# ScalarE's queue in a recurrent convolution kernel: joint copies and exponentials moved within a slot

## The chip, the cores and the metric

The kernel runs on one core of a Trainium2 chip. The metric is the device time of one execution in microseconds. Before the change the median of three runs is 2022.85 us (2019.47 to 2024.12).

The engines of a core have queues of their own and work in order, each on its queue: TensorE (PE, matmuls), VectorE (DVE), ScalarE (ACT), GpSimd (POOL) and SyncE (SP, which only issues DMAs here). They wait for each other by semaphores. An instruction that waits holds up all that stands behind it on its engine.

## The reference

32 images of 128 channels and 28 x 28 pixels go through 8 layers. Each layer is a 3 x 3 convolution from 128 to 128 channels, a bias and a rectification; then a small recurrent cell (two linear layers and a gate, on channel means) and attention over the image's earlier layers:

```
x = relu(conv(x, conv_w[idx]) + conv_b[idx])
seq = x.mean((-2, -1))
nh, nc = dsu(seq, ht, ct)                 # the cell; ht, ct = nh, nc
if idx != 0:                              # hx, cx = h and c of image 0
    k = k * dsu(k, hx, cx).h              # keys of the layers so far
    v = v * dsu(v.mean((-2, -1)), hx, cx).h   # values: whole images
q = x.mean((-2, -1))
w = softmax(q . k / sqrt(128))            # one weight for each earlier layer
x = x + sum_t w[t] * v[t];  k, v = append(k, q), append(v, x)
```

In keys' and values' updates the state of image 0 is used for all images. So image 0 ("the leader") has to be ahead of the others ("followers"). The result is the last layer's x.

## The kernel before

**Tasks and slots.** One convolution of one image (a task) is the work of one slot; 256 tasks lie in 264 slots in an order that a planner writes out before the program is built. The leader's tasks come every fifth slot at the start (slots 0, 5, ..., 35); after slot 35 all tasks are followers'. Later layers of an image follow at least five slots after the one before, so the work of several images is interleaved. Each engine's program is a function `step(slot)`, called for each slot in turn; it names the current task (`cur`, slot n), the one before (`prev`), the next (`near`) and those two and three slots back (`behind`, `behind3`).

**The convolution.** Even and odd columns are combined so that a convolution takes 12 instead of 18 products over half-width planes (4 terms by 3 tap rows instead of 2 halves by 9 taps); with the three parts below that makes 36 matmuls a slot. There are two "middle" terms (sums and differences of neighbouring columns) and two "end" terms. float32 products are made of three parts: rounded weight times rounded term, weight's rest times rounded term, rounded weight times term's rest. So each term tile comes as a rounded one (`mid_hi`, `end_hi`) and a rest (`mid_lo`, `end_lo`).

- VectorE forms the middle terms (`form_middle`, L1014 and L1015) two slots ahead and the end terms (`form_end`, L1021) one slot ahead; ScalarE adds the edges (`form_edges`, L864).
- ScalarE rounds: `round_middle` (L775) and `round_end`, which writes `end_hi` (L872) and the negation of the unrounded terms to `end_lo` (L873). One semaphore, `end_rounded`, is raised by the negation, so for both.
- GpSimd subtracts for `mid_lo` (`rest`, L1200, twice per task). It finishes `end_lo` by a DMA that adds `end_terms` (`add_end`, L1213), after `end_rounded`. In most slots it holds the next task's first subtraction until VectorE has made the attention factors of the task two slots back (`gated`).
- TensorE's order in a slot is: `begin` (3 matmuls, waits for the pair of banks and for the rounded middle terms and their rest), the scores of the task two slots back (L628), `begin_others` (6), `ends(prev)` (18 on the rounded end terms in two parts and 6 on `end_lo`, all L577), then `middle_sum(cur)` (9), which waits until ScalarE has copied the first product (`copy_first`, L840).
- ScalarE rectifies the result (`relu`, L885), which also sums the pixels, and copies that sum to a wide query and to the state (`make_query`, L895 and L897).

**Attention.** In the slot two after the task TensorE makes the scores, VectorE their maximum (`maximum`, L1036), ScalarE the exponentials and their sum (`exponentials`, L845, two records each), VectorE the factors (`make_factors`, L1042 to L1048) and the weighted sums over the earlier layers (`attend`, L1061, one instruction of about 1.03 us per earlier layer, parted over two slots). Three pairs of banks of PSUM go round, and the first part of a task's sums sets its pair free.

**Quads.** Keys' and values' updates of four consecutive slots' followers are done together in slots 1, 5, 9, ... (62 quads). One slot ahead ScalarE copies the leader's hidden state and candidates of each member's layer to joint tiles (`joint_copies`, L810 and L811, two copies of about 0.2 us for each of 2 to 4 members). In the quad's slot TensorE multiplies (`joint_first`, L671, which waits for the query), ScalarE rectifies (`joint_relu`, L819), TensorE multiplies again (`joint_second`, L683), ScalarE takes the tanh (L828), GpSimd combines (L1173 to L1179), ScalarE takes another tanh (L834), and GpSimd multiplies the state (L1191 and L1193). Scores of the quad's members wait for that.

**ScalarE's order.** What is moved stands in its `step` below. `alone` is true where no leader is two or three slots back, so in all slots after 38 and in most before. `SCRATCH_FREE` is 23: until then exponentials come later in the slot.

Of the kernel before, what the change touches and what calls it, by code (L numbers as in the profile page):

```python
# [20 lines left out]
DEPTH = 2  # L21
# [185 lines left out]
QUADS = {}  # L207
# [11 lines left out]
def done_by(slot):  # L219

    return sum(t.n <= slot for t in TASKS)


def conv_seq_kernel(nc, x, conv_w, conv_b, ih_w1, ih_b1, ih_w2, ih_b2, hh_w1, hh_b1, hh_w2, hh_b2, out):
    f32, f32r = mybir.dt.float32, mybir.dt.float32r
    ALU, ACT, AX = mybir.AluOpType, mybir.ActivationFunctionType, mybir.AxisListType

    with ExitStack() as ctx:
        def sb(name, shape, dt=f32):
            return ctx.enter_context(nc.sbuf_tensor(name, shape, dt))  # L230

        def sem(name):
            return ctx.enter_context(nc.semaphore(name))
# [13 lines left out]
        end_terms = [sb(f"end_terms{b}", [128, 2, PLANE]) for b in range(DEPTH)]  # L247
        end_hi = [sb(f"end_hi{b}", [128, 2, PLANE], f32r) for b in range(2)]
        end_lo = [sb(f"end_lo{b}", [128, 2, PLANE], f32r) for b in range(2)]
# [86 lines left out]
        end_rounded = sem("end_rounded")  # L336
# [94 lines left out]
        def some(eng, signal, count):  # L431
            if count > 0:
                eng.wait_ge(signal, count)
# [8 lines left out]
        def leader(slot, ago):  # L442
            t = AT.get(slot - ago)
            return t if t is not None and t.leads else None

        def follower(slot, ago):
            t = AT.get(slot - ago)
            return t if t is not None and not t.leads else None
# [292 lines left out]
        def _(act):  # L741
# [36 lines left out]
            def hidden_state(m):  # L778
                act.wait_ge(hh_mm, m + 1)
                nc.scalar.activation(hidden[R:2 * R, m, :], hh_ps[R:2 * R, :], ACT.Relu,  # L780
                                     bias=b1[R:2 * R, :]).then_inc(hh_relu, 1)
# [8 lines left out]
            def own_tanh(kind, t):  # L790
                d, cols = own(kind, t), own_cols(kind, t)
                act.wait_ge(own_gates_mm, d + 1)
                some(act, own_link, 2 * d)
                nc.scalar.activation(gates[:, 0:GATES, cols], gate_ps[:, :, cols], ACT.Tanh).then_inc(own_tanh_done, 1)
# [7 lines left out]
            def joint_copies(quad):  # L802

                some(act, joint_gates_mm, quad.index - 1)
                some(act, joint_done, quad.index - 1)
                for t in quad.members:
                    m, cols, n = t.layer + 1, quad.cols[t], 2 * t.layer
                    act.wait_ge(hh_relu, m + 1)
                    act.wait_ge(seq_done, m)
                    nc.scalar.activation(joint_hidden[R:2 * R, quad.half, cols], hidden[R:2 * R, m, 0:n], ACT.Copy)  # L810
                    nc.scalar.activation(joint_gates[:, quad.half, GATES, cols], gates[:, GATES + m, 0:n],  # L811
                                         ACT.Copy).then_inc(joint_copied, 1)
# [29 lines left out]
            def exponentials(t):  # L842
                l, b = t.layer, t.attending % 2
                act.wait_ge(max_ready, t.attending + 1)
                nc.scalar.activation(weights[:, b, 0:l], score_ps[:, 0:l], ACT.Exp, bias=neg_max[:, b, :],  # L845
                                     accum_out=weights[:, b, l:l + 1]).then_inc(exp_ready, 1)
# [19 lines left out]
            def round_end(t):  # L866

                some(act, conv_done, done_by(t.n - 2))
                act.wait_ge(end_formed, t.number + 1)
                act.wait_ge(edges_formed, t.number + 1)  # L870
                terms = end_terms[t.n % DEPTH][:, :, :]
                nc.scalar.activation(end_hi[t.n % 2][:, :, :], terms, ACT.Copy)  # L872
                nc.scalar.activation(end_lo[t.n % 2][:, :, :], terms, ACT.Copy, scale=-1.0).then_inc(end_rounded, 1)  # L873

            def relu(t):

# [22 lines left out]
            def step(slot):  # L899
                cur, prev, near, quad = AT.get(slot), AT.get(slot - 1), AT.get(slot + 1), QUADS.get(slot)  # L900
                lead, lead3, behind = leader(slot, 2), leader(slot, 3), follower(slot, 2)
                updates = lead3 is not None and lead3.layer > 0
                late = cur is not None and cur.late
                if updates:
                    own_tanh("upd", lead3)
                if quad:
                    joint_relu(quad)
                alone = not lead and not updates
                if alone and cur is not None:
                    round_end(cur)  # L910
                if behind and behind.layer and slot > SCRATCH_FREE:
                    exponentials(behind)
                if lead:
                    own_relu("seq", lead)
                if updates:
                    own_cells("upd", lead3)
                if not alone and cur is not None:
                    round_end(cur)
                if late:
                    round_middle(cur)  # L920
                elif cur is not None:
                    copy_first(cur)
                if quad:
                    joint_tanh(quad)
                if lead:
                    own_tanh("seq", lead)
                if near is not None and not near.late:
                    round_middle(near)
                if round_in(slot - 2) is not None:
                    round_weights(round_in(slot - 2))  # L930
                if quad:
                    joint_cells(quad)
                if lead:
                    own_cells("seq", lead)
                if behind and behind.layer and slot <= SCRATCH_FREE:
                    exponentials(behind)
                if lead:
                    hidden_state(lead.layer + 1)
                    if lead.layer:
                        own_relu("upd", lead)  # L940
                if slot == 0:
                    setup()
                    hidden_state(0)
                if prev is not None:
                    relu(prev)
                if late:
                    copy_first(cur)
                if prev is not None:
                    make_query(prev)
                if QUADS.get(slot + 1):  # L950
                    joint_copies(QUADS[slot + 1])
                if near is not None:
                    form_edges(near)
                if updates:
                    exponentials(lead3)
                if round_in(slot) is not None:
                    prepare(round_in(slot))
# [8 lines left out]
            for slot in range(SLOTS):  # L966
                step(slot)
# [299 lines left out]
```

## Time and profile before

| | |
|---|---|
| median of three runs | 2022.85 us |
| the profiled execution's own time | 2024.24 us |
| its span, first to last instruction | 2022.4 us |
| mean granted TensorE clock | 0.972 |
| TensorE busy (matmuls) | 1847.1 us, 91% |
| VectorE busy | 1755.4 us, 87% |
| ScalarE busy | 1333.2 us, 66% |
| GpSimd busy | 970.4 us, 48% |
| the chain that ended last, by engine | PE 51%, DVE 30%, issue 7%, ACT 6%, POOL 5%, DMA 1% |

The profile is of one execution. "Busy" is the time in which an engine had a compute instruction at work; DMA issues and waits aren't in it. The chain is followed back from the last instruction, at each step to what released it or to the instruction before it on its engine. "Issue" is time in which the engine waited for nothing that the profile shows. Times in rows are microseconds from the span's start; L12 is line 12 of the kernel; PE is a matmul and PEld the load of its weights.

### The profile page before, as it was taken

Reading aid. Unit: us, or ns where it says so; the run is one execution under the profiler, and the core shown is the slowest. Engines: PE = TensorE matmul, PEld = TensorE weight load, DVE = VectorE, ACT = ScalarE, POOL = GpSimd, SP = SyncE. Lnnn points to the kernel's source line nnn. Section 1 sums busy time; section 2 is a strip of 40 time slices with the busy share of each in tenths; the row PEclk is TensorE's granted clock in tenths of the full one; section 3 lists DMA queues with packets and bytes.
Section 4 is the critical chain, followed back from the end, with each engine's and each line's share of the span. In section 5 each row is a group of like instructions: output and inputs, shape, how many; then the busy total and the mean of one; then the engine's idle time right before and its main releaser. Section 6 shows DMA issues by size and latency. Waiting matters only on the chain.

```text
span 2022.4 us, 34727 instructions
## 1 busy us (share of the span) xinstructions
PE 1847.1 (91%) x10709; PEld 1775.4 (88%) x10709; DVE 1755.4 (87%) x3155; ACT 1333.2 (66%) x3496; POOL 970.4 (48%) x1550
## 2 busy tenths in 40 slices
PE   7988986889999999999999999999999999999975
PEld 7888885788999889998999999999999999988875
DVE  5577776898899988889999999999999987889999
ACT  5766653556766667767667767766677667767653
POOL 3444552444544545554555455445554545545432
PEclk8999987899999999999999999999999999999987
DMA  7765552466666667666666676666666766666643
GB/s 220 227 193 153 154 127 84 119 167 181 174 172 183 178 155 192 179 170 175 180 178 177 177 186 179 178 181 180 177 177 177 186 188 177 167 172 164 154 136 92
DMA packets 86441, 343.18 MB, mean 170 GB/s; under 512 B 10410, under 2 KB 10484, under 8 KB 86260
## 3 DMA queue, kind: packets, MB, share of 16 engines
q1 hardware_dynamic: 49396, 238.19, 35.3%
q0 software_dynamic: 36864, 102.78, 27.6%
q8 instruction: 89, 1.46, 0.3%
q14 instruction: 92, 0.75, 0.1%
HBM read 219.03 MB, written 19.14 MB: 118 GB/s over the span
## 4 chain that ended last, share of the span: by engine, by line
PE 51%; DVE 30%; issue 7%; ACT 6%; POOL 5%; DMA 1%; ACTq 0%; DVEq 0%; SPq 0%; POOLq 0%
PE banks L577 48%; DVE hist_all L1061 11%; DVE banks L1061 6%; DVE mid_terms L1014 2%; DVE end_terms L1021 2%; DVE mid_terms L1015 2%; DVE banks L994 2%; ACT end_lo L873 1%; PE banks L683 1%; POOL mid_lo L1200 1%; ACT end_hi L872 1%; PE banks L628 1%; DVE factors L1044 1%; DMA x_in<-in_x 1%; ACT joint_hidden L810 1%
## 5 line engine op out<-in xcount | busy, mean ns | idle before, releaser
L1200 POOL TENSOR_TENSOR mid_lo<-mid_terms,mid_hi 128x392 fp32r<-128x392 f32 x512 | 547.3, 1087 | 317.5 <-DVE factors L1044 243.8
L577 PE MATMUL banks<-mid_hi,w_hi 128*128 128x378 f32 (+1 forms) x1536 | 561.3, 365 | 103.8 <-DVE hist_all L1061 69.6
L577 PE MATMUL banks<-end_hi,end_weight 128*128 128x378 f32 (+1 forms) x3072 | 599.7, 345 | 13.8 <-DVE banks L994 13.0
L577 PEld LDWEIGHTS banks<-end_hi,end_weight 128*128 128x128 f32 x3072 | 546.1, 192 | 22.8 <-issue 21.5
L1213 POOL DMA_DIRECT2D end_lo<-end_terms x256 | 228.0, 891 | 665.4 <-ACT end_lo L873 652.9
L577 PE MATMUL banks<-mid_lo,w_hi 128*128 128x378 f32 (+1 forms) x1536 | 525.2, 342 | 0.0
L577 PE MATMUL banks<-mid_hi,w_lo 128*128 128x378 f32 (+1 forms) x1536 | 524.9, 342 | 0.0
L577 PEld LDWEIGHTS banks<-mid_hi,w_hi 128*128 128x128 f32 x1536 | 295.3, 192 | 133.4 <-DVE hist_all L1061 94.4
L1061 DVE SCALAR_TENSOR_TENSOR hist_all<-hist_all,factors 128x784 f32<-128x784 f32 x360 | 385.7, 1072 | 3.6
L885 ACT ACTIVATE banks<-banks,conv_bias 128x784 f32<-128x784 f32 x217 | 192.4, 887 | 278.4 <-PE banks L577 276.9
L1061 DVE SCALAR_TENSOR_TENSOR banks<-hist_all,factors,banks 128x784 f32<-128x784 f32 x319 | 330.9, 1037 | 5.8
L577 PE MATMUL banks<-end_lo,end_weight 128*128 128x378 f32 (+1 forms) x1536 | 311.9, 338 | 0.5 <-DMA end_lo<-end_terms 0.5
L577 PEld LDWEIGHTS banks<-mid_hi,w_lo 128*128 128x128 f32 x1536 | 295.4, 192 | 0.0
L577 PEld LDWEIGHTS banks<-mid_lo,w_hi 128*128 128x128 f32 x1536 | 295.0, 192 | 0.0
L577 PEld LDWEIGHTS banks<-end_lo,end_weight 128*128 128x128 f32 x1536 | 274.9, 190 | 0.8 <-DMA end_lo<-end_terms 0.8
L872 ACT ACTIVATE end_hi<-end_terms 128x784 fp32r<-128x784 f32 x256 | 219.6, 858 | 29.4 <-DVE end_terms L1021 8.8
L994 DVE TENSOR_TENSOR banks<-first_product,banks 128x392 f32<-128x392 f32 x256 | 144.6, 565 | 105.4 <-PE banks L577 104.6
L1061 DVE SCALAR_TENSOR_TENSOR hist_all<-hist_all,factors,banks 128x784 f32<-128x784 f32 x217 | 223.7, 1031 | 6.6
L775 ACT ACTIVATE mid_hi<-mid_terms 128x784 fp32r<-128x784 f32 x256 | 219.1, 857 | 4.6 <-PE banks L577 3.3
L873 ACT ACTIVATE end_lo<-end_terms 128x784 fp32r<-128x784 f32 x256 | 215.9, 843 | 0.0
L1021 DVE TENSOR_TENSOR end_terms<-hist_all 128x728 f32<-128x728 f32 x224 | 210.7, 940 | 0.5 <-DMA end_lo<-end_terms 0.5
L1014 DVE TENSOR_TENSOR mid_terms<-hist_all 128x392 f32<-128x392 f32 x224 | 162.1, 724 | 1.6 <-POOL mid_lo L1200 0.9
(94 smaller groups left out, 1760.9 us busy)
## 6 DMA issues: line engine op xcount, KB each, us to landing
end_weight<-end_weights SPq DMA_DIRECT2D x256, 768.0 KB, 4.3
end_lo<-end_terms POOLq DMA_DIRECT2D x256, 392.0 KB, 4.0
x_in<-in_x SPq DMA_DIRECT2D x32, 392.0 KB, 4.2
out<-hist_all SPq DMA_DIRECT2D x32, 392.0 KB, 5.5
end_weights<-hist_all SPq DMA_DIRECT2D x8, 768.0 KB, 4.0
hist_all<-in_L_conv_conv_w SPq DMA_DIRECT2D x8, 576.0 KB, 4.7
hist_all<-in_L_conv_ih_w SPq DMA_DIRECT2D x1, 48.0 KB
hist_all<-in_L_conv_hh_w SPq DMA_DIRECT2D x1, 48.0 KB
```

The lines of the kernel that those rows point to most:

```text
L577: mm = nc.tensor.matmul(bank[:, o0 * HALF:o1 * HALF], w[:, row, :], terms[:, (o0 + row - 1) * HALF:(o1 + row - 1) * HALF], start=fresh and ...
L775: nc.scalar.activation(mid_hi[t.n % 2][:, :, :], mid_terms[t.n % 2][:, :, :], ACT.Copy).then_inc(mid_rounded, 1)
L872: nc.scalar.activation(end_hi[t.n % 2][:, :, :], terms, ACT.Copy)
L873: nc.scalar.activation(end_lo[t.n % 2][:, :, :], terms, ACT.Copy, scale=-1.0).then_inc(end_rounded, 1)
L885: nc.scalar.activation(dst, both_banks(t), ACT.Relu, bias=conv_bias[:, l:l + 1], accum_out=state[:, t.image, 0, l:l + 1]).then_inc(relu_do ...
L994: nc.vector.tensor_tensor(diff_bank(t), first_product[:, :], sum_bank(t), ALU.subtract).then_inc(seeded, 1)
L1014: nc.vector.tensor_tensor(rows[:, 0], even, odd, ALU.add)
L1015: nc.vector.tensor_tensor(rows[:, 1], odd, even, ALU.subtract).then_inc(mid_formed, 1)
L1021: nc.vector.tensor_tensor(view(end_terms[t.n % DEPTH][:, :, :], 0, [[PLANE + 1, 2], [HALF, H], [1, HALF - 1]]), view(both, 1, [[PLANE - 1, ...
L1061: ins = nc.vector.scalar_tensor_tensor(dst, planes(layer_of(t, u)), factors[:, b, u:u + 1], acc, ALU.mult, ALU.add)
L1200: nc.gpsimd.tensor_tensor(mid_lo[t.n % 2][:, m, :], mid_terms[t.n % 2][:, m, :], mid_hi[t.n % 2][:, m, :].bitcast(f32), ALU.subtract).then ...
L1213: nc.gpsimd.dma_start(end_lo[t.n % 2][:, :, :], end_terms[t.n % DEPTH][:, :, :], accum_op=ALU.add).then_inc(end_rested, 16)
```

## The change

Two edits in ScalarE's queue. First, the copies for the next slot's quad are issued ahead of the rectification of the task before, not behind its query. Second, `round_end` is parted: it now only rounds, and `negate_end` writes the negation and raises `end_rounded`. Where `alone` is true, the exponentials of the task two slots back come between the two; elsewhere the negation follows the rounding directly, as it did. No instruction is added or removed, and no other engine's program is touched.

```diff
-                terms = end_terms[t.n % DEPTH][:, :, :]
-                nc.scalar.activation(end_hi[t.n % 2][:, :, :], terms, ACT.Copy)
-                nc.scalar.activation(end_lo[t.n % 2][:, :, :], terms, ACT.Copy, scale=-1.0).then_inc(end_rounded, 1)
+                nc.scalar.activation(end_hi[t.n % 2][:, :, :], end_terms[t.n % DEPTH][:, :, :], ACT.Copy)
+
+            def negate_end(t):
+
+                nc.scalar.activation(end_lo[t.n % 2][:, :, :], end_terms[t.n % DEPTH][:, :, :], ACT.Copy,
+                                     scale=-1.0).then_inc(end_rounded, 1)
...
                     round_end(cur)
                 if behind and behind.layer and slot > SCRATCH_FREE:
                     exponentials(behind)
+                if alone and cur is not None:
+                    negate_end(cur)
...
                 if not alone and cur is not None:
                     round_end(cur)
+                    negate_end(cur)
...
+                if QUADS.get(slot + 1):
+                    joint_copies(QUADS[slot + 1])
                 if prev is not None:
                     relu(prev)
                 if late:
                     copy_first(cur)
                 if prev is not None:
                     make_query(prev)
-                if QUADS.get(slot + 1):
-                    joint_copies(QUADS[slot + 1])
                 if near is not None:
                     form_edges(near)
```

## Rows read from the trace of the kernel before

**Rows 1.** Busy by stretch, three periods of 8 slots: PE, PEld, DVE, ACT, POOL.

```profile
982.17:1040.03 57.86, 55.24 (x330) 53.56 (x329) 54.18 (x94) 40.50 (x105) 29.12 (x47) 1.00 0.67 179
...
sum 173.36, PE 165.75 PEld 160.73 DVE 162.07 ACT 121.57 POOL 88.27; mean PE 55.25 PEld 53.58 DVE 54.02 ACT 40.52 POOL 29.42
```

**Rows 2.** Waits over the span: who waited for whom, us in total, times, longest.

```profile
ACT weights L845 <- DVE neg_max L1036: 145.8, 92, 3.3
...
PE banks L577 <- DVE hist_all L1061: 69.6, 67, 4.8
...
DVE inv_sum L1042 <- ACT weights L845: 55.0, 54, 2.6
...
PE banks L628 <- POOL state L1193: 18.0, 17, 2.0
...
PE banks L577 <- ACT first_product L840: 10.1, 8, 2.9
```

**Rows 3.** Timeline, ScalarE, slots 120 and 121. Columns: start, us, instruction, times, [idle before].

```profile
982.17 0.89 ACT L885 ACTIVATE banks<-banks,conv_bias 128x784 f32<-128x784 f32 x1 [1.77 <-PE banks L577]
...
983.63 0.21 ACT L810 ACTIVATE joint_hidden<-hidden 32x8 f32<-32x8 f32 x1
...
985.21 0.21 ACT L811 ACTIVATE joint_gates<-gates 128x6 f32<-128x6 f32 x1
...
985.73 0.86 ACT L872 ACTIVATE end_hi<-end_terms 128x784 fp32r<-128x784 f32 x1
986.49 0.84 ACT L873 ACTIVATE end_lo<-end_terms 128x784 fp32r<-128x784 f32 x1
987.24 0.25 ACT L845 ACTIVATE weights<-banks,neg_max 128x7 f32<-128x7 f32 x1
```

**Rows 4.** Timeline, VectorE, slot 121.

```profile
984.95 0.17 DVE L1036 TENSOR_REDUCE neg_max<-banks 128x1 f32<-128x7 f32 x1 [0.32 <-PE banks L628]
...
987.61 0.17 DVE L1042 RECIPROCAL inv_sum<-weights 128x1 f32<-128x1 f32 x1 [1.68 <-ACT weights L845]
```

**Rows 5.** Timeline, TensorE, slots 121 to 123.

```profile
983.64 0.42 PE L671 MATMUL banks<-state,w 128*32 128x8 f32 x8
...
992.38 0.45 PE L577 MATMUL banks<-mid_hi,w_hi 128*128 128x392 f32 x1 [0.83 <-DVE hist_all L1061]
...
1001.11 0.44 PE L577 MATMUL banks<-mid_hi,w_hi 128*128 128x392 f32 x1 [1.34 <-DVE hist_all L1061]
```

**Rows 6.** Timeline, VectorE and GpSimd, end of slot 121.

```profile
992.24 1.46 DVE L1014 TENSOR_TENSOR mid_terms<-hist_all 128x392 f32<-128x392 f32 x1
992.25 1.03 POOL L1200 TENSOR_TENSOR mid_lo<-mid_terms,mid_hi 128x392 fp32r<-128x392 f32 x1
...
993.62 0.55 DVE L1015 TENSOR_TENSOR mid_terms<-hist_all 128x392 f32<-128x392 f32 x1
```

**Rows 7.** Chain that ended last, in order of time, around slot 61.

```profile
541.30 0.21 ACT joint_hidden L810
...
550.46 0.36 PE banks L628 x2
```

**Rows 8.** Waits from 500 to 980 us.

```profile
DVE inv_sum L1042 <- ACT weights L845: 11.5, 14, 1.7
```

**Rows 9.** Timeline, ScalarE, the rectification ahead of the quad of slot 229.

```profile
1760.64 0.89 ACT L885 ACTIVATE banks<-banks,conv_bias 128x784 f32<-128x784 f32 x1 [1.33 <-PE banks L577]
```

**Rows 10.** Timeline, ScalarE and TensorE, slot 122.

```profile
995.96 0.49 ACT L840 ACTIVATE first_product<-banks 128x392 f32<-128x392 f32 x1
...
998.03 0.34 PE L577 MATMUL banks<-mid_hi,w_hi 128*128 128x392 f32 x1
...
998.23 0.89 ACT L885 ACTIVATE banks<-banks,conv_bias 128x784 f32<-128x784 f32 x1 [1.03 <-PE banks L577]
```

**Rows 11.** DMA issues, us to landing; timeline, TensorE, end_lo in slot 123.

```profile
end_lo<-end_terms POOLq DMA_DIRECT2D x256, 392.0 KB, 4.0
...
1005.10 1.21 PE L577 MATMUL banks<-end_lo,end_weight 128*128 128x392 f32 x6
```

## The prediction, written before the changed kernel was run

> **What bounds the kernel now.** The span is 2022.4 us, of an execution of 2024.24 us. From slot 121 to slot 216 the trace repeats every 8 slots, 57.8 us each, at full granted clock; such a period holds 55.25 us of TensorE work and 54.02 us of VectorE work on average [rows 1]. So TensorE is the bound with 2.54 us of idle per period, and VectorE is so close behind that it sets the pace over part of each period. The waits over the whole span [rows 2] say whose lateness TensorE's idle time is: 69.6 us for VectorE's attention sums (L1061, which free a pair of banks), 18.0 us in 17 waits for GpSimd's new state (L1193), and 10.1 us for ScalarE's copy of the first product. One step upstream, VectorE stood 55.0 us, in 54 waits, for ScalarE's exponentials (L845), and ScalarE stood 145.8 us, in 92 waits, for VectorE's maximum. Both sit where the change is.
>
> **Where the copies cost.** Slot 121 opens such a period [rows 3]. ScalarE is idle 1.77 us until TensorE ends the convolution, rectifies at 982.17, then runs eight joint copies from 983.63 to 985.42, so 1.79 us, and only then the end terms: rounding at 985.73, negation at 986.49, exponentials at 987.24. The maximum that these exponentials need ended at 985.12 [rows 4]. VectorE waits 1.68 us for them and starts again at 987.61. I counted such waits on VectorE's timeline: 20 of at least 1.26 us, 12 of them in slots 121 to 209, once per period, each 1.67 or 1.68. From 987.61 VectorE then has no idle time until 1014.8, and TensorE catches up with it and waits for it: 0.83 us at 992.38 and 1.34 us at 1001.11 are the two largest pieces [rows 5].
>
> **The copies moved.** They go into the 1.77 us of idle ahead of the rectification. No wait is new in the steady part, since what they read was written slots earlier; they are pushed past nothing but the rectification and the query, and no DMA goes with them. Everything behind the old place starts up to 1.77 us earlier: edges, joint rectification, rounding. The joint rectification must still wait for TensorE's products, which run right after the query, from 983.64 for 0.42 us [rows 5]; so rounding starts near 984.4 instead of 985.73.
>
> **The exponentials between rounding and negation.** They need not wait for a negation of 0.75 us (987.24 less 986.49). Together: rounding 984.4 to 985.2, exponentials from about 985.2, done near 985.6, against 987.57 now. VectorE is ready at 985.93 (987.61 less 1.68). Its whole wait of 1.67 goes. What is late next is TensorE itself: VectorE can't gain more on it than the 2.54 us of a period.
>
> **What the shift does to a collision.** At 992.24 VectorE's L1014 took 1.46 us while GpSimd's subtraction L1200 started at 992.25 and took 1.03; its twin L1015, alone at 993.62, took 0.55, so this meeting costs 0.9 [rows 6]. After the change VectorE comes here 1.67 earlier. GpSimd's row of work hangs on the negation, which comes 1.77 earlier by the copies and 0.43 to 0.45 later by the exponentials, so only 0.9 to 1.3 earlier. VectorE's two sums would then run just ahead of that subtraction and lose nothing. But in slot 123 the same reckoning makes a meeting some 0.4 worse. I take 2.0 us per period, near the bare 1.67. Bounds: 0.8, if a meeting comes in (1.67 less 0.9), and 2.5, all of TensorE's idle. Over 12 periods: **24 us**, between 10 and 30.
>
> The row shows one engine's instruction drawn out by the whole length of the other's. The Trainium skill (SBUF — State Buffer, section "SBUF: two separate sides") says that a VectorE operation with two SBUF inputs and a GpSimd operation lock each other out for a whole instruction, the one that starts first winning. By that rule it is the order of the two starts that counts, and the sum would be 2.5 per period where VectorE comes first and 0.8 where GpSimd does; by a sharing of bandwidth every overlap would cost a little, and it would stay at 1.67.
>
> **Quads whose state is late.** In irregular stretches TensorE's scores wait for GpSimd's state. The chain of waits there begins at a copy (541.30) and goes through rounding, negation, GpSimd's issue and its state updates to TensorE at 550.46 [rows 7]. Copies gone (up to 1.79 earlier) and exponentials put ahead of the negation (0.45 later) leave 1.3 us; the 17 waits are 1.06 us each. They should mostly go: **14 us** of 18.0, with 8 as the lower bound, for quads whose idle time ahead of the rectification is 1.33.
>
> **VectorE elsewhere.** From 500 to 980 us VectorE waits 11.5 us in 14 waits for exponentials [rows 8]. TensorE's waits for L1061 outside the twelve periods are 69.6 less 12 x (0.83 + 1.34), 43.6 us, mostly early and in the tail, where few slots change order. I take **6 us**, between 0 and 15.
>
> **What it costs.** First, where idle time ahead of the rectification is shorter than the copies, they delay it, its query, and TensorE's joint products that wait for the query. Comparing the two in all 62 quads, 15 fall short, by 9.4 us together: 1.3 each in slots 9, 13 and 21, and 0.45 to 0.50 late in the run, as where idle is 1.33 [rows 9]. In the early ones the copies stood right behind the rectification and something is given back. I take 5 us, between 2 and 9.4. Second, in the 92 slots where the maximum comes late the negation now stands behind that wait, and the copy of the first product, the rounding of the middle terms and GpSimd's DMA issue come 0.75 later. In slot 122 ScalarE's idle time ahead of the next rectification is 1.03 and takes that up; the copy ends at 996.45, and TensorE needs it at 998.03 [rows 10]. GpSimd's DMA would be issued near 997, landing in 4.0 us, and TensorE uses end_lo at 1005.10 [rows 11]; GpSimd's next subtraction waits for the factors longer than that issue takes. So nothing, but for slots where the copy of the first product ends within 0.1 us of TensorE's need. I found four (25, 30, 35, 255), 3 us; upper bound 8 waits [rows 2] x 0.75, 6 us.
>
> **Sum.** 24 + 14 + 6 - 5 - 3 = 36 us. Against the profiled execution's own 2024.24 us, which is 1.4 above the median of 2022.85, that is 1988.2, or about **1987 us** on the median's footing. All ends in favour: 30 + 18 + 15 - 2 = 61, 1962 us. All against: 10 + 8 + 0 - 9.4 - 6 = 3 us, 2020 us. The likeliest case alone covers 1975 to 1998.
>
> **Rivals.**
> *All of TensorE's idle goes* (0.13): VectorE's drawn-out sums at the period's start get out of GpSimd's way too. For it: the reckoning at 992.24. Against: slot 123, and VectorE would have to be busy 54.0 of 55.3 us. 1962 us.
> *VectorE is the bound after all* (0.15): the wait for exponentials goes, but meetings with GpSimd take back half, and periods give 0.8. For it: VectorE's 54.02 in 57.8 us, and GpSimd moving less far than VectorE. 10 + 14 - 8 = 16 us, 2007 us.
> *The cover isn't there* (0.05): copies ahead of the rectification wake it late in every quad, and what the copies gave is lost, as 62 x 0.3 = 19 us on the joint products; 36 - 19 - 14 leaves 3: 2020 us. Against it: in slot 121 1.77 of idle against 1.79 of copies.
> *Slower* (0.05): the negation behind the late exponentials moves GpSimd's DMA issue, and its two subtractions behind it, onto VectorE's middle sums. Place: the 92 slots with a late maximum; price 0.85 to 0.9 each, if VectorE sets the pace there. It decides from 42 such new meetings on (36 / 0.87); with 70 the time is 2024 + 61 - 36, 2048 us. Against it: GpSimd's subtractions in slots 122 and 123 are held by the factors, not by the issue.
>
> **Chances.** Likeliest 0.62, rivals 0.13, 0.15, 0.05, 0.05. About 0.2% is what a measurement of this kernel can tell from no change, so 2019 to 2027 is "same". Faster 0.90, same 0.05, slower 0.05. Range 1966 to 2010: it takes in the half gain and leaves out the last two rivals and part of the first.
>
> **What would show it.** In quad slots ScalarE's rectification follows a copy with no idle time, and no copy stands behind the query. VectorE's wait for exponentials falls from 55 us to under 25, TensorE's for GpSimd's state from 18.0 to under 6. A period takes about 55.8 us instead of 57.8, with TensorE's work still 55.25. ScalarE's wait for the maximum moves from behind the negation to ahead of it and stays above 145 us. Wrong, if the periods stay at 57 us or longer with VectorE's wait gone (then its meetings with GpSimd grew: more executions of L1014 and L1015 above 1.2 us), or if TensorE's joint products L671 begin to wait for the query.

## The result and the profile after

The changed kernel takes 2004.59 us (median of four runs, 2001.41 to 2007.2), against 2022.86 us in the same comparison. The ratio is 0.9912, with a 95% interval of 0.9893 to 0.993, so 18 us faster (14 to 22). The forecast was 36 us: right in sign and inside the range, and twice too large. The profiled execution took 2004.08 us, with a granted TensorE clock of 0.967.

The page of the changed kernel: span, busy time of each engine, and the chain that ended last by engine.

```profile
span 2002.3 us, 34727 instructions
...
PE 1848.0 (92%) x10709; PEld 1780.9 (89%) x10709; DVE 1765.5 (88%) x3155; ACT 1336.6 (67%) x3496; POOL 986.6 (49%) x1550
...
PE 47%; DVE 33%; issue 8%; POOL 5%; ACT 5%; DMA 1%; DVEq 0%; ACTq 0%; SPq 0%; POOLq 0%
```

The same instructions ran in 20 us less, though VectorE and GpSimd were busy 10 and 16 us longer in them; VectorE's share of the chain rose from 30 to 33%. (Lines behind ScalarE's step have moved in the new file: VectorE's L1014 is L1020, L1021 is L1027, L1061 is L1067; GpSimd's L1200 is L1206, L1213 is L1219, L1193 is L1199.)

Who waited for whom over the span (us in total, times, longest), to be read against [rows 2]:

```profile
POOL end_lo L1219 <- ACT end_lo L875: 843.0, 237, 18.6
ACT weights L845 <- DVE neg_max L1042: 234.6, 165, 4.8
...
PE banks L577 <- DVE hist_all L1067: 51.4, 50, 5.5
...
DVE mid_terms L1020 <- POOL mid_lo L1206: 17.6, 14, 3.5
...
PE banks L628 <- POOL state L1199: 12.4, 17, 2.1
DVE inv_sum L1048 <- ACT weights L845: 12.0, 8, 2.6
```

What was meant to go is mostly gone: VectorE's wait for exponentials fell from 55.0 to 12.0 us, and TensorE's for VectorE's sums from 69.6 to 51.4. TensorE's wait for GpSimd's state fell only from 18.0 to 12.4, where under 6 was forecast. Three rows grew. GpSimd stands 843.0 us for the negation, where it stood 652.9; its subtractions' waits for the attention factors, which used to hide such lateness, shrank from 243.8 to 69.3 us. VectorE now waits 17.6 us in 14 waits for GpSimd's subtraction, where it waited 5.0 in 2. And ScalarE waits for the maximum in 165 slots instead of 92, for the rounding ends earlier and the negation no longer fills the time.

Busy time of two periods of 8 slots, first and mean, against [rows 1] (columns PE, PEld, DVE, ACT, POOL):

```profile
978.25:1034.68 56.43, 55.08 (x329) 53.58 (x329) 53.96 (x95) 40.69 (x106) 30.47 (x47) 1.00 0.68 183
...
sum 112.89, PE 110.34 PEld 107.32 DVE 108.03 ACT 81.39 POOL 61.27; mean PE 55.17 PEld 53.66 DVE 54.02 ACT 40.70 POOL 30.64
```

A period is 56.4 us instead of 57.8 here, and 56.6 as a mean over eleven; 55.8 was forecast. TensorE's work in it is 55.2 as before.

The slot ahead of the period's first quad and the quad's slot, TensorE's last product of the convolution and ScalarE (timeline: start, us, instruction), against [rows 3]:

```profile
975.94 1.22 PE L577 MATMUL banks<-end_lo,end_weight 128*128 128x392 f32 x6
...
978.13 0.21 ACT L811 ACTIVATE joint_gates<-gates 128x6 f32<-128x6 f32 x1
978.25 0.87 ACT L888 ACTIVATE banks<-banks,conv_bias 128x784 f32<-128x784 f32 x1
...
979.97 0.86 ACT L871 ACTIVATE end_hi<-end_terms 128x784 fp32r<-128x784 f32 x1
980.73 0.25 ACT L845 ACTIVATE weights<-banks,neg_max 128x7 f32<-128x7 f32 x1
```

The rectification now follows the copies without idle time, and rounding starts 1.72 us after it instead of 3.56. But the rectification itself is late. TensorE had ended the convolution at 977.16 (975.94 and 1.22), and a rectification that waits for nothing else starts 0.04 us after that; this one starts 1.09 after it, since ScalarE is still at the copies. So rounding comes 2.81 us after the convolution's end, where it came 3.60 after it before (985.73 less 982.13, the end of the convolution then): 0.79 earlier and not 1.3. The exponentials follow the rounding. VectorE and TensorE, against [rows 4] and [rows 5]:

```profile
981.22 0.15 DVE L1048 RECIPROCAL inv_sum<-weights 128x1 f32<-128x1 f32 x1
...
985.85 0.56 DVE L1020 TENSOR_TENSOR mid_terms<-hist_all 128x392 f32<-128x392 f32 x1
986.32 0.56 DVE L1021 TENSOR_TENSOR mid_terms<-hist_all 128x392 f32<-128x392 f32 x1
...
987.41 1.84 DVE L1067 SCALAR_TENSOR_TENSOR hist_all<-hist_all,factors 128x784 f32<-128x784 f32 x1
```

```profile
987.58 0.36 PE L628 MATMUL banks<-state,query_wide 128*128 128x4 f32 x2 [0.23 <-POOL state L1199]
...
994.77 0.45 PE L577 MATMUL banks<-mid_hi,w_hi 128*128 128x392 f32 x1 [0.95 <-DVE hist_all L1067]
```

`inv_sum` at 981.22 has no idle time in front: the 1.68 us are gone. The two sums at 985.85 and 986.32 take 0.56 each, so the meeting of [rows 6] is gone too, as was reckoned. But GpSimd's subtraction now starts at 987.40:

```profile
987.40 1.02 POOL L1206 TENSOR_TENSOR mid_lo<-mid_terms,mid_hi 128x392 fp32r<-128x392 f32 x1
```

and VectorE's next sum, which started 0.01 us later, took 1.84 us instead of 1.03. (The kernel split_if_early below has this meeting too, with 1.71 us, so it is no part of what the change loses against it.) TensorE's wait for VectorE, 0.83 and 1.34 us in the period before, is now 0.95 once, and a short wait for GpSimd's state is new.

### The profile page after: what moved, and what is told of

Read it like the earlier page. It is cut to its first block, busy times and chain, and to the rows that moved or that the text cites. A ratio compares the mean times of both kernels' runs of the same rounds, so it can differ in the third digit from the quotient of the medians.

```text
span 2002.3 us, 34727 instructions
## 1 busy us (share of the span) xinstructions
PE 1848.0 (92%) x10709; PEld 1780.9 (89%) x10709; DVE 1765.5 (88%) x3155; ACT 1336.6 (67%) x3496; POOL 986.6 (49%) x1550
## 3 DMA queue, kind: packets, MB, share of 16 engines
q8 instruction: 89, 1.46, 0.3%
## 4 chain that ended last, share of the span: by engine, by line
PE 47%; DVE 33%; issue 8%; POOL 5%; ACT 5%; DMA 1%; DVEq 0%; ACTq 0%; SPq 0%; POOLq 0%
PE banks L577 44%; DVE hist_all L1067 11%; DVE banks L1067 8%; DVE end_terms L1027 3%; DVE banks L1000 3%; DVE mid_terms L1020 3%; DVE mid_terms L1021 2%; POOL mid_lo L1206 2%; ACT end_lo L875 1%; PE banks L683 1%; PE banks L628 1%; DVE factors L1050 1%; DMA x_in<-in_x 1%; POOL state L1197 1%; POOL state L1199 1%
## 5 line engine op out<-in xcount | busy, mean ns | idle before, releaser
L1219 POOL DMA_DIRECT2D end_lo<-end_terms x256 | 227.6, 889 | 855.5 <-ACT end_lo L875 843.0
L577 PE MATMUL banks<-mid_hi,w_hi 128*128 128x378 f32 (+1 forms) x1536 | 561.1, 365 | 91.8 <-DVE hist_all L1067 51.4
L1206 POOL TENSOR_TENSOR mid_lo<-mid_terms,mid_hi 128x392 fp32r<-128x392 f32 x512 | 548.8, 1103 | 95.5 <-DVE factors L1050 69.3
L1067 DVE SCALAR_TENSOR_TENSOR hist_all<-hist_all,factors 128x784 f32<-128x784 f32 x360 | 389.7, 1083 | 3.6
L1067 DVE SCALAR_TENSOR_TENSOR banks<-hist_all,factors,banks 128x784 f32<-128x784 f32 x319 | 330.8, 1037 | 5.8
L1067 DVE SCALAR_TENSOR_TENSOR hist_all<-hist_all,factors,banks 128x784 f32<-128x784 f32 x217 | 223.6, 1030 | 6.6
L845 ACT ACTIVATE weights<-banks,neg_max 128x2 f32<-128x2 f32 (+6 forms) x224 | 58.5, 261 | 235.9 <-DVE neg_max L1042 234.6
L1027 DVE TENSOR_TENSOR end_terms<-hist_all 128x728 f32<-128x728 f32 x224 | 210.1, 938 | 5.5 <-DMA end_lo<-end_terms 5.4
```

Source lines behind the costliest of these rows:

```text
L577: mm = nc.tensor.matmul(bank[:, o0 * HALF:o1 * HALF], w[:, row, :], terms[:, (o0 + row - 1) * HALF:(o1 + row - 1) * HALF], start=fresh and ...
L1027: nc.vector.tensor_tensor(view(end_terms[t.n % DEPTH][:, :, :], 0, [[PLANE + 1, 2], [HALF, H], [1, HALF - 1]]), view(both, 1, [[PLANE - 1, ...
L1067: ins = nc.vector.scalar_tensor_tensor(dst, planes(layer_of(t, u)), factors[:, b, u:u + 1], acc, ALU.mult, ALU.add)
L1206: nc.gpsimd.tensor_tensor(mid_lo[t.n % 2][:, m, :], mid_terms[t.n % 2][:, m, :], mid_hi[t.n % 2][:, m, :].bitcast(f32), ALU.subtract).then ...
L1219: nc.gpsimd.dma_start(end_lo[t.n % 2][:, :, :], end_terms[t.n % DEPTH][:, :, :], accum_op=ALU.add).then_inc(end_rested, 16)
```

## Experiments

Twelve kernels were run, each in three rounds beside the kernel before. Ratios are to that kernel; a part per thousand is 2.0 us. Differences between two kernels are taken from their ratios, since not all of them ran in one comparison.

### The two edits apart

```diff
# copies_only: the kernel before, and
+                if QUADS.get(slot + 1):
+                    joint_copies(QUADS[slot + 1])
                 if prev is not None:
                     relu(prev)
...
                     make_query(prev)
-                if QUADS.get(slot + 1):
-                    joint_copies(QUADS[slot + 1])
```

> The joint copies stand ahead of the rectification, the negation stays directly behind the rounding, ahead of the exponentials. Theory A (the negation behind a late maximum gives a part back, by holding up GpSimd in the quads of three members): nothing is held up here, so a period of 8 slots loses no time in its second half; in its first half the exponentials are 0.75 us later than in the changed kernel, so VectorE gains 1.3 of its 1.67 us. Period about 56.5 us or less, early loss up to slot 45 about 5 us as in the changed kernel, and in all 2000 to 2006 us. Rival B (VectorE meets GpSimd whatever moves, and gives back in proportion to what it gains): the period gives 0.8 us, 2010 us.

1983.62 us, 0.9821 (0.9791 to 0.9852): 36 us faster than before, twice the gain of the whole change. Its waits and a period:

```profile
DVE inv_sum L1042 <- ACT weights L845: 26.3, 53, 2.6
...
PE banks L628 <- POOL state L1193: 5.1, 7, 2.0
...
DVE mid_terms L1014 <- POOL mid_lo L1200: 3.8, 1, 3.8
```

```profile
964.57:1020.99 56.42, 54.89 (x330) 53.69 (x329) 54.16 (x95) 40.89 (x107) 29.67 (x47) 1.00 0.70 183
```

Of TensorE's waits for GpSimd's state 5.1 us are left, and VectorE doesn't wait more for the subtraction than before. Theory A of the expectation had the sign, but asked for 2000 us or more; what the split takes away is larger than it said.

```diff
# split_only: the changed kernel, with joint_copies at its old place
-                if QUADS.get(slot + 1):
-                    joint_copies(QUADS[slot + 1])
                 if prev is not None:
                     relu(prev)
...
                     make_query(prev)
+                if QUADS.get(slot + 1):
+                    joint_copies(QUADS[slot + 1])
```

> The exponentials stand between rounding and negation, the joint copies at their old place behind the query. Theory A: the exponentials gain 0.75 us in the first half of each period and the late negation costs up to 1.0 in the second half, so a period stays within 0.5 us of 57.8; the rectifications of the early quads aren't delayed, so there is little loss before slot 45 but 3 us where the copy of the first product is late. 2012 to 2023 us. Rival B: 20 quads by 0.75 us less half, 2015 us, with a period of 57.4.

2026.14 us, 1.0022 (0.9997 to 1.0048): no gain. Its waits:

```profile
PE banks L628 <- POOL state L1199: 37.1, 34, 2.1
...
DVE inv_sum L1048 <- ACT weights L845: 29.6, 28, 2.7
...
DVE mid_terms L1020 <- POOL mid_lo L1206: 17.6, 14, 3.7
```

The exponentials did their part (29.6 us of waiting against 55.0), but TensorE's wait for GpSimd's state doubled, from 18.0 to 37.1. Both theories missed, on the slow side; the split alone is worth nothing or less.

### Where the split hurts

```diff
# split_if_early: the changed kernel, with
+SPLIT = [24, 27, 29, 32, 37, 39, 52, 53, 56, 57, ...]      # 41 slots
...
                     round_end(cur)
+                    if slot not in SPLIT:
+                        negate_end(cur)
...
-                if alone and cur is not None:
+                if alone and cur is not None and slot in SPLIT:
                     negate_end(cur)
```

> Both edits, but the negation stands behind the exponentials only in the 41 slots in which the changed kernel's ScalarE waited no more than 0.1 us for the maximum; elsewhere rounding and negation stay together. Theory A: the give-back of 1.0 us per period goes, so 12 periods by 1.0 us and some of the irregular slots: period 55.4 us, 1990 us (1986 to 1995). Rival B: GpSimd's and VectorE's meetings are what they are, no gain on the changed kernel, 2001 to 2006 us.

1978.95 us, 0.9793 (0.9761 to 0.9826), the lowest median of all. It is 24 us below the changed kernel by the two ratios, and 11 us better than Theory A's 1990. Waits and a period:

```profile
DVE inv_sum L1051 <- ACT weights L846: 16.6, 21, 2.6
...
PE banks L629 <- POOL state L1202: 5.0, 7, 2.1
...
DVE mid_terms L1023 <- POOL mid_lo L1209: 4.1, 1, 4.1
```

```profile
972.61:1028.62 56.01, 54.88 (x330) 53.68 (x329) 53.94 (x95) 40.90 (x106) 30.36 (x47) 1.00 0.69 185
```

Against copies_only, run beside it, it is 6 us faster by ratio (the intervals overlap, so that part isn't certain).

```diff
# split_if_late: the complement of split_if_early
-                    if slot not in SPLIT:
+                    if slot in SPLIT:
...
-                if alone and cur is not None and slot in SPLIT:
+                if alone and cur is not None and slot not in SPLIT:
```

> The complement of split_if_early: copies moved, and the negation stands behind the exponentials only where the maximum came late. If the loss of the changed kernel against split_if_early (some 24 us) is made in just those slots, this kernel has all of it and lacks the small gain of the early slots (5 us): 2005 to 2012 us. If instead the loss came from the mixture of the two, or from the early slots, it stands near copies_only, 1984 us.

2011.72 us, 0.9965 (0.9944 to 0.9985): 35 us slower than split_if_early. So the loss is made in the slots where the maximum is late, and the early slots' gain is missing on top.

```diff
# late_quads_too: split_if_early, and the late quad slots split as well
-                    if slot not in SPLIT:
+                    if slot not in SPLIT and not (quad and slot > 38):
# late_plain_too: split_if_early, and the late slots without a quad split as well
-                    if slot not in SPLIT:
+                    if slot not in SPLIT and (quad or slot < 39):
```

(In both the line behind the exponentials has the complement.)

> split_if_early, with the negation behind the exponentials also in the 31 quad slots after 38 whose maximum came late (so in 31 of 160 late slots). If the loss is made in the quads, where GpSimd's joint work is queued behind the DMA issue: 12 to 20 us slower than split_if_early, 1991 to 1999 us. If it is spread over all late slots: 31 of 160 of 24 us, so 5 us, 1984 us.

> split_if_early with the negation behind the exponentials also in the 129 late slots after 38 that are no quad's. The late quads alone cost 12 us of some 24. If the two parts add up: 12 us slower than split_if_early, 1991 us. By the medians of slot lengths, 0.2 us per period come from slot 122 and 0.3 from slots 127 and 128.

late_quads_too: 1991.23 us, 0.9855 (0.9836 to 0.9873), 12.5 us slower than split_if_early. late_plain_too: 1985.8 us, 0.9816 (0.9788 to 0.9845), 5 us slower where 12 were expected (the interval overlaps that of split_if_early). So 31 quad slots seem to cost more than 129 others, and the parts (17 us) don't make the 24 of both together. In late_quads_too the two rows of the changed kernel are back:

```profile
DVE mid_terms L1023 <- POOL mid_lo L1209: 16.5, 13, 3.5
...
PE banks L629 <- POOL state L1202: 12.0, 13, 2.1
```

### Which engine's lateness it is

```diff
# scalar_later: split_if_early, and in copy_first
+                if t.n > 38 and t.n not in SPLIT:
+                    for _ in range(3):
+                        some(act, idle_done, len(idled))
+                        idled.append(t.n)
+                        nc.scalar.activation(idle_tile[:, :], conv_bias[:, 0:2], ACT.Copy).then_inc(idle_done, 1)
```

> split_if_early, with three tiny chained copies of constants (about 0.7 us together) put into ScalarE's queue ahead of the copy of the first product, in the slots after 38 whose maximum came late. The negation stays early; only what stands behind it on ScalarE comes later, as it does in the changed kernel. If ScalarE's own queue carries the loss (the tanh, the middle rounding and the first product's copy come later): 1998 to 2005 us. If the negation's way through GpSimd carries it: at most 5 us slower than split_if_early, up to 1985 us.

1983.94 us, 0.9821 (0.9795 to 0.9847), 6 us slower than split_if_early (the intervals overlap). With the negation early, what stands behind it in ScalarE's queue can be 0.7 us late for little.

```diff
# gpsimd_waits / gpsimd_until_copy / gpsimd_until_mid: split_if_early, and in add_end, where t.n > 38 and t.n not in SPLIT
+                    pool.wait_ge(exp_ready, behind.attending + 1)
+                    pool.wait_ge(first_copied, t.number + 1)
+                    pool.wait_ge(mid_rounded, near.number + 1)
```

(One of the three lines in each kernel. The first stands only where there are exponentials, so for 157 tasks; the other two, and the copies of scalar_later, for all 183 tasks after slot 38 that are not in SPLIT. So 26 of them are held in which the changed kernel delays nothing.)

> split_if_early, but in the slots after 38 whose maximum came late GpSimd waits for the exponentials before it issues the DMA for end_lo. ScalarE's order is untouched. GpSimd is held 0.75 us less than in the changed kernel. If the hold-up of GpSimd's queue carries the loss: 10 to 20 us slower than split_if_early, 1989 to 1999 us. If ScalarE's own queue carries it: within 4 us of split_if_early.

> split_if_early, but in the 160 slots after 38 whose maximum came late GpSimd waits for ScalarE's copy of the first product before it issues the DMA for end_lo, 0.5 us longer than in gpsimd_waits. ScalarE's order is untouched. In the changed kernel GpSimd was held some 0.75 us beyond the exponentials. If lateness of GpSimd alone carries the loss, and it begins beyond a slack: between 1985 and 2000 us. If only both together carry it: within 4 us of split_if_early (1975 to 1983).

> As gpsimd_until_copy, but GpSimd waits for the rounding of the next middle terms too, some 1.35 us beyond the exponentials, so longer than in the changed kernel. If lateness of GpSimd alone carries the loss it is at least that of the changed kernel: 2000 us or more. If not: 1976 to 1988.

gpsimd_waits: 1980.68 us, 0.9798 (0.9768 to 0.9827): no loss, so the expectation of 10 to 20 us fell. gpsimd_until_copy: 1996.63 us, 0.9869 (0.9846 to 0.9892), 15 us slower than split_if_early. gpsimd_until_mid: 2149.45 us, 1.0621 (1.0596 to 1.0646), 167 us slower. Its waits:

```profile
POOL end_lo L1225 <- ACT mid_hi L776: 683.0, 153, 8.5
...
PE banks L578 <- DVE hist_all L1070: 102.8, 79, 5.5
DVE end_terms L1030 <- DMA end_lo<-end_terms: 85.8, 59, 3.5
```

ScalarE's order is the same in all three. Holding GpSimd until the exponentials are done costs nothing that can be measured, and each further bit costs more than the one before it.

```diff
# both_later: the edits of scalar_later and gpsimd_until_copy together
```

> scalar_later and gpsimd_until_copy together: both queues late as in the changed kernel or a little more, while the negation itself stays early. Every theory in which lateness of the two queues, and not the place of the negation as such, makes the loss, expects the changed kernel's time: 2000 to 2010 us. Under 1990 us the loss would be in something else.

2061.08 us, 1.0192 (1.0161 to 1.0222): 80 us slower than split_if_early. With the negation early in every late slot the loss can be made, and surpassed, by lateness of the two queues alone. The edits cost 6 and 15 us alone, but 80 is not their sum with something added: the three copies also delay the copy of the first product, so GpSimd is held longer here than in gpsimd_until_copy. The traces give how long. In slot 122 and its like, a late slot of each period, GpSimd's DMA issue begins this long after the exponentials' end (median of eleven periods), and the kernel is this much slower than split_if_early:

| kernel | issue after the exponentials, us | slower by, us | of it in the eleven periods, us |
|---|---|---|---|
| gpsimd_waits | 0.54 | 1 | 0.7 |
| gpsimd_until_copy | 0.94 | 15 | 0.4 |
| changed kernel | 1.06 | 24 | 7.9 |
| both_later | 1.50 | 80 | 45.7 |
| gpsimd_until_mid | 1.69 | 167 | 98.7 |

The cost rises with GpSimd's lateness, and the changed kernel stands where that order puts it. But within the periods it loses 7.9 us, and gpsimd_until_copy, held nearly as long, 0.4; so something beside that lateness is at work there (below, "Ahead of a quad").

```diff
# pool_joint_first: the changed kernel, and in GpSimd's step
+                if quad and not lead and not (lead3 and lead3.layer):
+                    joint_begin(quad)
                 if cur is not None:
                     add_end(cur)
...
-                if quad:
+                if quad and (lead or (lead3 and lead3.layer)):
                     joint_begin(quad)
```

> The changed kernel with GpSimd's three joint instructions put ahead of its DMA issue for end_lo in quad slots (all after slot 38). If the issue behind the late negation holds up GpSimd's joint work, that work now starts when the tanh is there, 0.45 us earlier per quad of three members, and a period gives some 0.4 us: 2000 us. If the tanh itself, which stands behind the negation on ScalarE, is what is late, GpSimd gains nothing and the DMA issue comes 1.3 us later: 2004 us, or slower where the landing of end_lo is late.

2084.93 us, 1.0317 (1.0282 to 1.0352): 80 us slower than the changed kernel, far more than expected. One of its waits:

```profile
DVE end_terms L1027 <- DMA end_lo<-end_terms: 71.7, 33, 4.8
```

The DMA for `end_lo` issued behind the joint work lands too late: VectorE can't write the next end terms, and stands for it 71.7 us.

### Where in the run

Each kernel's profiled execution, against the one before: the growth of the time between the starts of the rectifications of the tasks in the slots named, in us. Slots 119 to 207 are eleven periods.

```
slots               0-24   24-43  43-119  119-207  207-257
changed              4.8     1.6   -10.7    -13.0     -3.2
copies_only         -0.4    -2.4   -14.4    -16.1    -11.0
split_only           0.9     3.7     2.1     -7.4      4.1
split_if_early       7.7    -1.6   -17.0    -20.9     -8.3
late_quads_too       0.4    -1.8   -11.1    -19.7     -1.9
late_plain_too       1.4     1.3   -15.8    -18.4     -9.4
gpsimd_until_copy    8.0    -1.4    -8.4    -20.5     -3.9
gpsimd_until_mid     1.4    -3.0    26.5     77.8     20.4
scalar_later         7.6     1.8   -15.8    -20.1     -7.9
both_later          -0.6    -1.3     5.9     24.8      4.4
```

Against split_if_early, late_quads_too and gpsimd_until_copy lose in the same places: 5.9 and 8.6 us in slots 43 to 119, 6.4 and 4.4 in the tail, but only 1.2 and 0.4 in the eleven periods. There the other late slots cost 2.5 us, and both kinds together, in the changed kernel, 7.9: more than the sum.

## Why the forecast was twice too large

**What bounds the kernel: right.** In split_if_early TensorE works 54.9 of 56.0 us of a period; gains came out of its waits for VectorE and GpSimd as said. (The count of long waits for exponentials was short: 27 over the span are of 1.26 us or more, 20 of them after 480 us. No term of the sum uses it.)

**The copies under idle time: right alone, wrong beside the split.** In copies_only the rectification ahead of a quad starts over 0.3 us after the convolution's end in only six quads after slot 38, and the 5 us priced for late rectifications in 15 quads didn't show: copies_only is 2.8 us faster up to slot 43, where most of that lateness lies, and keeps its gain in the tail. In the changed kernel 29 quads after slot 38 have it late, by 26 us together, 1.04 each at the first quad of a period (median). The idle time was spent twice. The copies fill it to 0.02 us (1.77 against 1.79), and in the slot ahead of the quad the negation now waits for the maximum too, so all behind it on ScalarE, the copies last, comes a microsecond later.

**2.0 us per period: right as a size, but not for this kernel.** Over eleven periods split_if_early gains 20.9 us, 1.90 each, copies_only 1.46. The changed kernel gains 13.0, 1.19 each. By the ends of TensorE's convolutions (medians over the periods) split_if_early gains 0.1, 1.45 and 0.4 us in slots 121, 122 and 123 and nothing in the other five; the changed kernel loses 0.2 in slot 121 and gains 1.2 and 0.4 in the next two. So what it lacks inside a period it lacks in the first quad's slot and the one behind it.

**Late states and VectorE elsewhere, 14 + 6: right for the copies.** Outside the periods and from slot 43 on, copies_only gained 25.4 us, the changed kernel 13.9.

**The negation behind a late maximum: this step failed.** I costed it at "nothing", but for 3 us at four copies of the first product. It cost 24 us: changed kernel against split_if_early, whose only difference is that. I had followed the queues in slots 122 and 123, where ScalarE's idle time of 1.03 us takes the lateness up and GpSimd's next subtraction waits for the factors anyway. I did not follow them in two other kinds of slot: the one ahead of a quad, where the copies have taken ScalarE's idle time, and the quad's own, where the joint work stands right behind GpSimd's DMA issue.

*Ahead of a quad.* The chain that ended last in the changed kernel runs through the copies, the late rectification and GpSimd's joint work to TensorE (pieces of it: start, us, what):

```profile
978.13 0.21 ACT joint_gates L811
978.34 0.90 ACT banks L888 x2
...
981.08 0.75 ACT end_lo L875
...
982.25 0.13 POOL end_lo L1219
...
987.29 0.16 POOL state L1199
...
987.58 0.36 PE banks L628 x2
```

TensorE's scores in the quad's slot come 0.26 us later after the convolution's end than in split_if_early, and those of the next slot wait 0.23 us for GpSimd's state, which in split_if_early they don't. In the kernel before, the maximum of such a slot had come before the negation's end, so the slot was not among my 92. That these two make the loss of a period is read from the trace; no kernel holds them apart.

*In a quad's slot.* The second quad slot of the period, in the changed kernel. ScalarE (timeline):

```profile
1010.85 0.26 ACT L845 ACTIVATE weights<-banks,neg_max 128x3 f32<-128x3 f32 x1 [1.43 <-DVE neg_max L1042]
...
1011.11 0.85 ACT L875 ACTIVATE end_lo<-end_terms 128x784 fp32r<-128x784 f32 x1
```

ScalarE waits 1.43 us for the maximum between rounding and negation, again in a slot that was not among the 92. GpSimd:

```profile
1012.34 0.87 POOL L1219 DMA_DIRECT2D end_lo<-end_terms  x1 [4.99 <-ACT end_lo L875]
...
1017.62 0.86 POOL L1199 TENSOR_TENSOR state<-state,factor 128x7 f32<-128x7 f32 x1
1018.45 1.03 POOL L1206 TENSOR_TENSOR mid_lo<-mid_terms,mid_hi 128x392 fp32r<-128x392 f32 x1
```

Its issue comes 5.81 us after the rectification in slot 124 (1006.53), where it came 5.11 after it before. Then its state updates meet VectorE's sums: the last one, on 7 elements, took 0.86 us. In the kernel before, the same update was:

```profile
1022.62 0.20 POOL L1193 TENSOR_TENSOR state<-state,factor 128x7 f32<-128x7 f32 x1
```

VectorE at the same place in the changed kernel, and in the kernel before:

```profile
1017.50 0.92 DVE L1027 TENSOR_TENSOR end_terms<-hist_all 128x728 f32<-128x728 f32 x1
1019.51 0.57 DVE L1020 TENSOR_TENSOR mid_terms<-hist_all 128x392 f32<-128x392 f32 x1 [1.08 <-POOL mid_lo L1206]
1019.99 2.83 DVE L1021 TENSOR_TENSOR mid_terms<-hist_all 128x392 f32<-128x392 f32 x1
```

```profile
1025.39 1.40 DVE L1014 TENSOR_TENSOR mid_terms<-hist_all 128x392 f32<-128x392 f32 x1
1026.72 1.39 DVE L1015 TENSOR_TENSOR mid_terms<-hist_all 128x392 f32<-128x392 f32 x1
```

It has nothing to do until the subtraction has ended and given back the buffer of middle terms (1.08 us of idle), and its second sum then takes 2.83 us. At this place of the period the loss is covered: TensorE waits for nobody from 1008 to 1034 us, and late_quads_too, which has the same scene, keeps split_if_early's period to 0.1 us:

```profile
1010.78 0.57 DVE L1023 TENSOR_TENSOR mid_terms<-hist_all 128x392 f32<-128x392 f32 x1 [1.09 <-POOL mid_lo L1209]
1011.26 2.81 DVE L1024 TENSOR_TENSOR mid_terms<-hist_all 128x392 f32<-128x392 f32 x1
```

It is in the irregular stretches that late_quads_too pays for its late quads. Over the span, VectorE's middle sums took 370 us in the changed kernel, 361 before and 349 in split_if_early; GpSimd's state updates 127, 109 and 113.

The rival "VectorE is the bound after all" forecast 2007 us, and 2004.59 were measured, but much of that is luck. It had 0.8 us per period, where 1.2 were measured, and 6 us outside the periods, where it was 14; and its mechanism was meetings alone, while the late negation sets off the meetings and makes GpSimd's state and buffers late as well.

Two rows show which of two meeting instructions pays. VectorE's at 987.41, 0.01 us behind, was drawn out by 0.81 us, most of the other's 1.02; the update of 7 elements at 1017.62 paid with 0.66 us under VectorE's sum that had begun at 1017.50. The Trainium skill (SBUF — State Buffer, section "SBUF: two separate sides") states an exclusive lock, between a VectorE operation with two SBUF inputs and a GpSimd operation that reads SBUF, held by whoever starts first. These two rows agree with it. [Rows 6] doesn't: there VectorE's record begins 0.01 us ahead, and it is VectorE's that was drawn out, by 0.9 us. So for starts this close the records don't tell who pays.

**What stays open.** Lateness of GpSimd is shown to cost, and more with each bit of it; lateness of ScalarE's queue alone costs little. How the 24 us divide between late states, the buffer of middle terms, the landing of the DMA and meetings wasn't taken apart: the kernels that hold GpSimd make all four at once. Whether the two queues' lateness adds up to more than its parts is open, since in both_later GpSimd is also held longer. The idle time spent twice has no price of its own either: in split_only the rectification is on time, but there the copies stand behind it again.

## To carry to other kernels

Of a step that is put behind a wait, follow the queue of each engine that waits for that step in every kind of slot, not in one: what stands right behind it in the other queue decides. Slots in which a wait is absent now may get it when the work ahead of it moves up, so count those by the order of events, not by the present wait rows. Idle time can be spent once: where two edits both go into it, add them up in that slot before calling either free. And put a move that shortens an idle time and a move that reorders behind a wait into kernels of their own first; here one was worth 36 us alone, and the other took half of that back.

## What was not expected of the hardware

- A GpSimd update of 7 elements, 0.20 us alone, took 0.86 us while VectorE ran a sum of two tensors in SBUF.
- The start varies from execution to execution: split_if_early and gpsimd_until_mid have the same order of work up to slot 38, and their profiled executions differ by 6.3 us between slots 0 and 24. So the 4.8 us that the changed kernel's execution lost there can't be put down to the change.
- Holding one DMA issue back longer costs ever more: between 0.94 and 1.69 us after the exponentials (gpsimd_until_copy and gpsimd_until_mid, slot 122 of the periods) lie 152 us. They are not spread evenly: of the 9.0 us that a period grows by, two of its eight slots (122 and 125 in the first period) have 8.8.
